# Attention over halves of 512 queries, with P V gathered in two blocks of four key chunks

## What was changed

The attention goes over 64 halves of 512 queries. All eight chunks of `prob` are kept (`prob[k]`, 512 columns), so P V is gathered in two blocks of four chunks, at unit 20 of its own half and at unit 4 of the next. The scores use three PSUM banks of 512 columns in a ring and the maxima tiles four; a half is 32 units of one score matmul and one tile. The tiles run 20 ahead, so that a half's maxima are turned at entry 17 of the half before. The sums take chunks 6 and 7 straight from `prob` on TensorE, and ScalarE copies them out. The division moves to the last stage: the attention stores the undivided rows and the inverse sums, and GpSimd multiplies the loaded rows by the inverse, loaded broadcast over each head's partitions.

```diff
         U = KC * HG
-        TILES = HG * QT
-        M0, M1, TURN = 2, 27, 28
-        SUMS, INVERT, DIVIDE = 4, 12, TURN
-        PARTS = 4
-        RING = 4
+        NH = NB * NG
+        COLS = HG * TT
+        TILES = COLS * NB
+        RING = 3
+        MRING = 4
+        AHEAD = 20
+        TURN = TILES - AHEAD + 5
+        ENTRIES = TILES + 1
+        BLOCKS = 2
+        PER = U // BLOCKS
+        CHUNKS = KC // BLOCKS
+        GATHER_AT = 5
+        SUM_STEP = 1
+        BEFORE_SUMS = SUM_STEP * PER + GATHER_AT
+        PLACES = U + 1
         ADDED = 6
         A = HG * (ADDED - 1)
-        W = HG * L // P
+        RAW_AT = GATHER_AT + 1
+        COMBINE = TILES - AHEAD + 1
+        INVERT = 6
+        LOADS = 7
+        W = BLK // DH
-        q_stack = [sb(f"q_stack{p}", [STACK + 2, HG, L], F32R) for p in range(2)]
+        q_stack = [sb(f"q_stack{p}", [STACK + 2, NB, HG, BLK], F32R) for p in range(2)]
-        prob = [sb(f"prob{k}", [P, HG, L]) for k in range(RING)]
-        acc = [sb(f"acc{p}", [P, HG, L]) for p in range(2)]
+        prob = [sb(f"prob{k}", [P, HG, BLK]) for k in range(KC)]
+        acc = [sb(f"acc{p}", [P, HG, BLK]) for p in range(2)]
+        neg_part = [sb(f"neg_part{p}", [P, NB, COLS]) for p in range(2)]
-        raw = sb("raw", [P, L])
-        m_bank = [ctx.enter_context(nc.psum_tensor(f"b_m{k}", [P, L], F32)) for k in range(2)]
-        score = [ctx.enter_context(nc.psum_tensor(f"b_score{k}", [P, BLK], F32)) for k in range(2)]
-        out_bank = ctx.enter_context(nc.psum_tensor("b_out", [P, L], F32))
+        raw = [sb(f"raw{p}", [P, BLK]) for p in range(2)]
+        m_bank = [ctx.enter_context(nc.psum_tensor(f"b_m{k}", [P, BLK], F32)) for k in range(MRING)]
+        score = [ctx.enter_context(nc.psum_tensor(f"b_score{k}", [P, BLK], F32)) for k in range(RING)]
+        out_bank = ctx.enter_context(nc.psum_tensor("b_out", [P, BLK], F32))
...
+        START = [("tile", 0, k) for k in range(TILES)] + [("turn", 0, 0)] + [("tile", 1, k) for k in range(AHEAD)]
+        def entries(n):
+            if isinstance(n, int) and n == NH - 1:
+                return []
+            rest = [("tile", 1, k) for k in range(AHEAD, TILES)]
+            if isinstance(n, int) and n == NH - 2:
+                return rest + [("turn", 1, 0)]
+            found = rest + [("tile", 2, k) for k in range(AHEAD)]
+            return found[:TURN] + [("turn", 1, 0)] + found[TURN:]
+        def used(n, e):
+            return n * ENTRIES + (len(START) + e)
...
+            def set_maxima(r, count):
+                sp.wait_ge(m_free, count)
+                p, j = r // 2 % 2, r % 2
                 for s in range(2):
+                    sp.dma_start(q_stack[p][STACK + s:STACK + s + 1, j, :, :].bitcast(F32),
+                                 max_half[s][:].bitcast(F32)).then_inc(max_set, 16)
...
+            def half(i, r):
+                n = i * 4 + r
+                if r % 2 == 0 and not early(n, 2) and not (isinstance(n, int) and n == NH - 2):
+                    g, p = i * 2 + (r // 2 + 1), 1 - r // 2
+                    for h in range(HG):
+                        sp.wait_ge(scored, place(n - 1, U - HG + h) + 1)
+                        load_head(g, p, h)
+                    sp.wait_ge(gathered, n * BLOCKS)
+                    load_v(g, p)
+                if not early(n, 1):
+                    store_raw(n - 1, i * 2 + (r - 1) // 2, r + 3)
+                if not early(n, 2):
+                    store_inverse(n - 2)
+                if ("turn", 1, 0) in entries(n):
+                    set_maxima(r + 1, used(n, entries(n).index(("turn", 1, 0))) + 1)
+                if not early(n, 1):
+                    move_sums(n - 1)
...
+            def unit(i, r, u):
+                n, p = i * 4 + r, r // 2
                 h, kc = u % HG, u // HG
+                if u == 0:
+                    pe.wait_ge(max_set, n * 32 + 32)
+                if not (early(n, 1) and u < RING):
+                    pe.wait_ge(read_out, place(n, u) - (RING - 1))
+                nc.tensor.matmul(place_bank(n, u)[:], k_stack[p][:, h, kc * P:(kc + 1) * P],
+                                 q_stack[p][:, r % 2, h, :], start=True, stop=True).then_inc(scored, 1)
+            def gather(i, r, step):
+                n, p = i * 4 + r, r // 2
+                if step == 0:
+                    pe.wait_ge(v_loaded[p], i * 16 + 16)
+                    if not early(n, 1):
+                        pe.wait_ge(raw_made, n)
+                pe.wait_ge(read_out, place(n, (step + 1) * PER - 1) + 1)
+                for kc in range(CHUNKS * step, CHUNKS * (step + 1)):
+                    for h in range(HG):
+                        last = nc.tensor.matmul(out_bank[h * DH:(h + 1) * DH, :], v_in[p][:, kc, h * DH:(h + 1) * DH],
+                                                prob[kc][:, h, :], tile_position=(0, h * DH),
+                                                start=kc == 0, stop=kc == KC - 1)
                 last.then_inc(gathered, 1)
+            def make_sums(n, odd):
+                pe.wait_ge(pool_added, (n + 1) * A)
+                pe.wait_ge(read_out, sums_place(n) - (RING - 1))
+                parts = [acc[odd]] + prob[ADDED:]
+                for k, part in enumerate(parts):
+                    for h in range(HG):
+                        last = nc.tensor.matmul(sums_bank(n)[h * DH:(h + 1) * DH, :], ones_block[:], part[:, h, :],
+                                                start=k == 0, stop=k == len(parts) - 1, tile_position=(0, h * DH))
+                last.then_inc(scored, 1)
+            def fill(i, r, bank, entry, count):
+                if count is not None:
+                    pe.wait_ge(m_free, count)
+                kind, ahead, k = entry
                 if kind == "tile":
+                    t = r + ahead
+                    p, h, qt, j = t // 2 % 2, k // (TT * NB), k // NB % TT, k % NB
+                    if k % (TT * NB) == 0:
+                        pe.wait_ge(head_loaded[p][h], (i + t // 4) * (16 * LOADS) + 16 * LOADS)
+                    last = nc.tensor.matmul(bank[:], q_stack[p][0:STACK, t % 2, h, qt * P:(qt + 1) * P],
+                                            k_stack[p][0:STACK, h, j * BLK:(j + 1) * BLK], start=True, stop=True)
                 else:
+                    pe.wait_ge(neg_made, i * 4 + (r + ahead + 1))
+                    last = nc.tensor.transpose(bank[0:COLS, 0:P], neg_max[:], ident[:])
                 last.then_inc(m_filled, 1)
+            def half(i, r):
+                n = i * 4 + r
+                plan = entries(n)
                 for u in range(U):
+                    unit(i, r, u)
+                    for e in ((u,) if u < TURN else (u, u + 1) if u == TURN else (u + 1,)):
+                        if e < len(plan):
+                            fill(i, r, m_of(r, e), plan[e], used(n, e) - (MRING - 1))
+                    step, at = u // PER, u % PER
+                    if at == GATHER_AT - 1:
+                        if step > 0:
+                            gather(i, r, step - 1)
+                        elif not early(n, 1):
+                            gather(i - 1 if r == 0 else i, (r + 3) % 4, BLOCKS - 1)
+                        if step == SUM_STEP and not early(n, 1):
+                            make_sums(n - 1, (r + 1) % 2)
...
+                    if h == 0 and not early(n, 1):
+                        act.wait_ge(gathered, n * BLOCKS + (kc // CHUNKS - (BLOCKS - 1)))
+                        if kc < ADDED:
+                            act.wait_ge(pool_added, n * A + (HG * max(kc, 1) - A))
+                    act.wait_ge(scored, place(n, u) + 1)
+                    nc.scalar.activation(prob[kc][:, h, :], place_bank(n, u)[:], ACT.Exp).then_inc(read_out, 1)
+                    if u == RAW_AT and not early(n, 1):
+                        take_raw(n - 1, r + 3, i * 2 + (r - 1) // 2)
+                    if u == turn:
+                        maxima_high(m_of(r, turn), n + 1, used(n, turn) + 1)
...
+            def combine(odd, count):
+                dve.wait_ge(m_free, count)
+                nc.vector.tensor_tensor(neg_max[:], neg_part[odd][:, 0, :], neg_part[odd][:, 1, :], ALU.min
+                                        ).then_inc(neg_made, 1)
+            def invert(n):
+                dve.wait_ge(sums_moved, n * 64 + 64)
+                if not early(n, 1):
+                    dve.wait_ge(inverse_stored, n * 16)
                 nc.vector.reciprocal(inverse[:], sums_in[:]).then_inc(inverse_made, 1)
...
...
-            with pool.Fori(0, NB * B) as n:
+            def divide(n):
+                pool.wait_ge(a_loaded, n * 16 + 16)
+                pool.wait_ge(inverse_loaded, n * (16 * HG) + 16 * HG)
+                nc.gpsimd.tensor_tensor(a_in[:], a_in[:], a_half[1][:].bitcast(F32), ALU.mult).then_inc(a_divided, 1)
+            def low_and_power(n):
                 pool.wait_ge(a_high, n + 1)
```

(279 more changed lines are left out.)

82 lines of the change are left out of this document (20 added, 62 removed).

## The program it belongs to

```python
q, k, v = split(ln(x) @ Wq.T), split(ctx @ Wk.T), split(ctx @ Wv.T)
scores = where(mask, einsum('bhqd,bhkd->bhqk', q, k) / sqrt(32), -inf)
x = x + merge(einsum('bhqk,bhkd->bhqd', softmax(scores), v)) @ Wo.T
y = ln(x); y_prev = y shifted by one token, zero first
xr, xk = mu_r*y + (1-mu_r)*y_prev, mu_k*y + (1-mu_k)*y_prev
out = x + sigmoid(xr @ Wr.T) * (square(relu(xk @ Wk2.T)) @ Wv2.T)
```

## Baseline

| What | Value |
|---|---|
| median of 3 runs | 3,567.82 us (3,561.59 to 3,572.74) |
| span of the profiled execution | 3,560.2 us |
| TensorE busy over the span | 3,338.0 us, 94% |
| VectorE, ScalarE, GpSimd busy | 67%, 45%, 46% |
| attention stage | from about 645 to about 2,740 us |
| TensorE, VectorE, GpSimd busy, 700 to 1,200 us | 476.2, 365.6, 372.1 us |
| granted clock, 700 to 1,200 us | 0.97 |
| GpSimd addition of 128x1024 (L655) | mean 2,406 ns |
| GpSimd subtraction of 128x2048 (L880) | mean 4,875 ns |

### Profiler output for the unedited kernel

The page is one execution under the profiler, slowest core; times in us unless marked ns, Lnnn a source line. Parts: engine busy times, 40 slices in busy tenths (PEclk is TensorE's granted clock), DMA queues, the critical chain, the costliest instruction groups (busy, mean ns, idle before and its releaser), DMA issues. The chain is left out here.

```text
span 3560.2 us, 60311 instructions
## 1 busy us (share of the span) xinstructions
PE 3338.0 (94%) x19600; PEld 2040.1 (57%) x19600; DVE 2386.3 (67%) x2800; ACT 1625.5 (46%) x2827; POOL 1616.2 (45%) x698
## 2 busy tenths in 40 slices
PE   7999999799999999999999999999996699999999
PEld 5888887344444444444444444444442588888887
DVE  4444453676767767767677776676675577777775
ACT  2222222165655655555555555565564233433332
POOL 0000000286867867767677686686785111111010
PEclk8999999699999999999999999999998799999999
DMA  5555564413222232232322322323221222111221
GB/s 190 205 198 200 200 211 152 110 52 100 61 80 79 61 103 62 71 87 62 90 68 61 103 61 73 85 61 90 69 61 46 68 71 71 58 54 64 71 71 47
DMA packets 181213, 331.89 MB, mean 93 GB/s; under 512 B 31836, under 2 KB 66692, under 8 KB 181028
## 3 DMA queue, kind: packets, MB, share of 16 engines
q1 hardware_dynamic: 181032, 329.06, 30.0%
HBM read 209.20 MB, written 118.10 MB: 92 GB/s over the span
## 5 line engine op out<-in xcount | busy, mean ns | idle before, releaser
L685 ACT ACTIVATE b_prob<-b_score 128x512 f32<-128x512 f32 x2048 | 1143.7, 596 | 864.6 <-PE b_score L557 840.8
L713 DVE TENSOR_REDUCE b_neg_max<-b_m 128x1 f32<-128x1024 f32 x1024 | 1233.1, 1223 | 388.3 <-PE b_m L586 377.2
L655 POOL TENSOR_TENSOR b_acc<-b_acc,b_prob 128x1024 f32<-128x1024 f32 x512 | 1200.5, 2406 | 0.0
L557 PE MATMUL b_score<-b_q_stack,b_k_stack 99*128 99x512 f32 x2048 | 788.8, 441 | 77.4 <-issue 54.0
L586 PE MATMUL b_m<-b_k_stack,b_q_stack 97*128 97x512 f32 x2048 | 730.8, 440 | 34.2 <-DMA b_k_stack<-mask_rows 31.1
L568 PE MATMUL b_out<-b_prob,b_v_in 128*32 128x256 f32 x8192 | 668.2, 402 | 0.1
L557 PEld LDWEIGHTS b_score<-b_q_stack,b_k_stack 99*128 99x128 f32 x2048 | 395.4, 195 | 410.4 <-ACT b_prob L685 181.8
L655 POOL TENSOR_TENSOR b_acc<-b_prob 128x1024 f32<-128x1024 f32 x128 | 302.3, 2375 | 597.7 <-ACT b_prob L685 597.6
L586 PEld LDWEIGHTS b_m<-b_k_stack,b_q_stack 97*128 97x128 f32 x2048 | 353.0, 196 | 321.0 <-issue 236.4
L568 PEld LDWEIGHTS b_out<-b_prob,b_v_in 128*32 128x32 f32 x8192 | 166.9, 109 | 352.9 <-issue 247.0
L271 POOL TENSOR_TENSOR a_rstd<-a_variance,a_power 128x4 f32<-128x4 f32 x16 | 16.2, 1012 | 520.4 <-DVE a_variance L321 520.4
(11 more groups left out here) (86 smaller groups left out, 2712.7 us busy)
## 6 DMA issues: line engine op xcount, KB each, us to landing
b_q_stack<-q_half SPq DMA_DIRECT2D x384, 128.0 KB
b_k_stack<-k_half SPq DMA_DIRECT2D x384, 128.0 KB
q_half<-a_q_out SPq DMA_DIRECT2D x32, 1024.0 KB, 5.8
k_half<-a_k_out SPq DMA_DIRECT2D x32, 1024.0 KB, 5.4
a_x_in<-in_x_dram SPq DMA_DIRECT2D x16, 1024.0 KB, 7.9
a_c_in<-in_ctx_dram SPq DMA_DIRECT2D x16, 1024.0 KB, 5.8
v_rows<-a_v_out SPq DMA_DIRECT2D x64, 256.0 KB, 2.9
b_v_in<-v_rows SPq DMA_DIRECT2D x32, 512.0 KB, 4.3
```

Of the source, the lines that this page charges most:

```text
L557: nc.tensor.matmul(score[half][:], k_stack[p][:, h, kc * P:(kc + 1) * P], q_stack[p][:, h, half * BLK:(half + 1) * BLK], start=True, stop= ...
L655: nc.gpsimd.tensor_tensor(acc[p][:, h, :], prob[0][:, h, :] if kc == 1 else acc[p][:, h, :], prob[kc % RING][:, h, :], ALU.add).then_inc(p ...
L685: nc.scalar.activation(prob[kc % RING][:, h, half * BLK:(half + 1) * BLK], score[half][:], ACT.Exp).then_inc(exp_made, 1)
L713: nc.vector.tensor_reduce(neg_max[:, k:k + 1], bank[:], mybir.AxisListType.X, ALU.max, negate=True).then_inc(m_free, 1)
```

## Forecast, written ahead of the run

VectorE was to set the pace between blocks: 22.7 us of work plus idling of 1.8, 4.5 and 0.6 us made a half 29.6 us, 64 halves 1,894 us, 200 us less; with 10 us for the last stage, 3,375 us (3,275 to 3,480).

## On the chip

New time over old: 1.163, so slower.

| What | Before | After |
|---|---|---|
| median | 3,567.8 us | 4,149.2 us (4,147.8 to 4,153.7) |
| ratio | | 1.163, 95% interval 1.161 to 1.165 |
| span of the profiled execution | 3,560.2 us | 4,147.8 us |
| mean granted clock | 0.955 | 0.871 |
| period in the attention | 64.6 us a group | 41.8 us a half, so 83.6 for two |

The kernel is 581 us slower. A window of the changed kernel, in the middle of the attention: span, then busy us (and instructions) of TensorE, its weight loads, VectorE, ScalarE and GpSimd, the clock, the DMA share, GB/s.

A forecast was written before the change was run, and what follows sets the result against it.

The forecast's parts named there:

- the sum of VectorE's work: Attention, one half: VectorE's 32 tiles, the turn and the inverse take 22.7 us, at 0.69 us per 512-column PSUM reading.
- GpSimd's 20 additions, about 1.2 us each, fit: Attention, one half: GpSimd's 20 additions of about 1.2 us each fit into the half's 29.6 us.
- a half 29.6 us: Attention: one half of 512 queries takes 29.6 us, 64 of them 1,894 us, 200 us less than before.
- The prediction's strongest way to a slower time: Attention: many small waits for VectorE lower the clock, TensorE's 26 us a half become 40 or more, about 4,000 us; slower 0.06.
- The rest of the sum: Whole kernel: attention 200 us less, last stage 10 us more, 3,375 us in all.
- The wait for the maxima at a change of group: Attention: TensorE's 2.93 us wait at each group change should go, as maxima are turned at unit 17 of 32.
- A gather of four chunks: P V block: a gather takes 3.6 us, of which four PSUM banks cover 2.5 us for VectorE.
- the gather and the sums: P V block with the sums behind it: 6.3 us, of which four PSUM banks cover 2.5 us.
- a reduction of 512 columns in a run: Attention, between blocks: VectorE's 512-column reading of PSUM takes 0.69 us, against 0.48 us for a score and a tile.
- the two blocks idle it: Attention, one half: VectorE starves 1.8 us at one block and 4.5 us at the one with the sums, restart included.
- the 10 us allowed for it: Last stage: 10 us added for start and contention of the division, an operation of 4.9 us on GpSimd.

## Review

### Why the prediction was wrong

**The main cause.** The change adds an operation on VectorE with two operands in SBUF, the minimum of two 128x16 tiles of partial maxima, and places it where GpSimd has a backlog of additions. It waited until GpSimd had nothing left: 11.6 us in 62 of 64 halves, 720.8 us in all, with TensorE idle for 11.4 us of it each time and at the lower clock for about 4 us after. With the minimum made by an operation of one operand, and nothing else changed, the kernel took 3,315.7 us in place of 4,149.2. TensorE's idle time is 708 of these 833 us; as an estimate, each of the 62 stretches of 4 us at the lower clock costs half its length, 124 us in all, which makes up the rest. With the two-operand form kept and one pause put into GpSimd's run it took 3,336.1 us. The kernel before took 3,567.8. So the whole slowdown, and more, is that wait.

The Trainium skill's page "SBUF — State Buffer", section "Who interferes with whom", says: "A DVE instruction with two SBUF inputs contends with a GpSimd instruction that reads SBUF" (DVE is VectorE). Its section "SBUF: two separate sides" adds that the one that starts first has the shared ports for its whole instruction. The trace agrees on who is shut out: the reductions from PSUM and the one-operand minimum (0.17 us) ran inside GpSimd's runs. On how long, the measurement goes further: the minimum waited not for one addition of 1.25 us but for all ten. In the six traced kernels with long waits of the minimum there are 253 of them, and every one ended 0.03 to 0.04 us behind the last addition before GpSimd paused.

**The step that failed** is the sum of VectorE's work, "Its 32 tiles, the turn and the inverse are 22.7 us a half", with "GpSimd's 20 additions, about 1.2 us each, fit". With it the prediction made a half 29.6 us; the half took 41.8. The minimum had no term, and GpSimd was checked for its sum alone (24 us in a half) and not for what its run shuts out. The profile before had the case once. In its last group but one the division, two operands of 128x1024 in SBUF and 1.2 to 1.6 us in the other 31 groups, fell into a run of additions. The timeline of the kernel before, VectorE and then GpSimd:

```profile
2695.53 32.75 DVE L740 TENSOR_TENSOR b_result<-b_raw,b_inverse_wide 128x1024 f32<-128x1024 f32 x1 [5.76 <-DMA b_inverse_wide<-inverse_rows]
```

```profile
2689.87 37.33 POOL L655 TENSOR_TENSOR b_acc<-b_acc,b_prob 128x1024 f32<-128x1024 f32 x16
```

It is hidden in a mean of 2,513 ns over 32; minimum, median and maximum (1,226, 1,554 and 32,748 ns) show it. In 30 of the other groups the division came 0.4 to 0.5 us before the end of the run's last addition, and in the last one behind it.

**The prediction's strongest way to a slower time**, many small waits that let the clock fall, named about 4,000 us. That this is near the measured time is chance, as the mechanism was another. The clock did fall, to 0.82, but behind one wait of 11.4 us a half; with that wait gone and the small waits left it was 0.98. The Trainium skill's page "TensorE: Matmul & The Clock Gate", section "HAM oscillation — how this bites in real kernels", describes this form: a wait in each round, after which the round starts cold. The trace agrees, with 0.63 us a matmul behind the wait against 0.40.

**The rest of the sum came close**, as the kernel with the one-operand minimum shows: 3,315.7 us against 3,375 forecast. The wait for the maxima at a change of group went: the trace puts one wait of TensorE down to their DMA in place of 31. A gather of four chunks took 3.57 us (3.6 forecast), the gather and the sums 6.14 (6.3). Two terms of VectorE were mis-sized against each other: a reduction of 512 columns in a run costs 0.60 us from start to start (16 in 9.65 us), not 0.69, and the two blocks idle it 2.44 and 5.30 us, not 1.8 and 4.5. VectorE in the kernel with the one-operand minimum:

```profile
1509.81 9.65 DVE L719 TENSOR_REDUCE b_neg_part<-b_m 128x1 f32<-128x512 f32 x16 [5.30 <-PE b_m L610]
```

Over 32 tiles the first is 2.9 us too much, the second 1.4 us too little, so half of the first error was offset by luck. A half took 28.4 us in the mean against 29.6. The last stage starts behind a wait for GpSimd of 25.1 us in place of 14.9, which is the 10 us allowed for it.

**Two blocks or four.** With the wait gone, two blocks of four chunks cost 64 us more than four of two (3,315.7 and 3,251.8 us). With the two-operand minimum four blocks took 3,282.9 us, since the minimum there nearly always got in behind the addition under way, and 3,827.4 us with the minimum one reduction later. So the block count acts mostly through where the minimum falls. Why VectorE gets in between two additions in one place and not in the other stays open.

### What to carry to other kernels

Before placing a VectorE operation with two SBUF operands beside GpSimd's work, price it at what can be left of GpSimd's back-to-back run, not at its own size, and look at the maximum of such operations in the trace, not at their mean. A reduction over one operand, or a pause in GpSimd's run, avoids it. A tiny operation that TensorE waits for is as critical as a large one: the wait here was circular, since GpSimd stopped only when TensorE had starved it.

### What the runs showed of the hardware that was not expected

A VectorE operation with two SBUF operands that doesn't get in behind GpSimd's current addition missed all that followed without a pause: 9 further ones in the changed kernel, 13 of double width in the kernel before. All 253 long waits of the minimum lasted to the end of the run. It is all or one: of 64 minima in the kernel with four blocks of two chunks, 62 took at most 1.3 us and two over 11 us. Moving it by 0.1 us changed neither the long waits with two blocks nor the short ones with four; moving it by one reduction in the four-block kernel turned 0.6 into 7.2 us. What decides between the two stays open.
